# Three pairs of PSUM banks for row products, y positions loaded first, and projections in blocks of four steps

**Profile.** The page is one execution under the profiler, slowest core; times in us unless marked ns, Lnnn a source line. Parts: engine busy times, 40 slices in busy tenths (PEclk is TensorE's granted clock), DMA queues, the critical chain, the costliest instruction groups (busy, mean ns, idle before and its releaser), DMA issues.

```text
span 989.1 us, 24497 instructions
## 1 busy us (share of the span) xinstructions
PE 798.1 (81%) x9542; PEld 475.4 (48%) x9542; DVE 722.4 (73%) x998; ACT 571.1 (58%) x757; POOL 406.7 (41%) x452
## 2 busy tenths in 40 slices
PE   3979889225969934898898898898898898898895
PEld 3534458213449922454554554454454454454453
DVE  4687734106937683889889889889889889889885
ACT  3201334002143344778778778778778778778773
POOL 6200001000010035665665665665675675576530
PEclk9998898757989976999999999999999999999999
DMA  5000040241005486577577688577688687678650
GB/s 217 12 0 1 0 86 22 28 87 14 1 1 159 114 241 198 159 211 228 170 204 237 169 210 229 170 204 233 172 207 226 177 204 232 174 200 231 178 151 12
DMA packets 96882, 142.70 MB, mean 144 GB/s; under 512 B 42672, under 2 KB 80912, under 8 KB 92256
## 3 DMA queue, kind: packets, MB, share of 16 engines
q1 hardware_dynamic: 84096, 114.43, 42.2%
q0 software_dynamic: 12448, 25.35, 9.4%
q10 hardware_dynamic: 288, 2.21, 0.6%
HBM read 108.90 MB, written 14.68 MB: 125 GB/s over the span
## 4 chain that ended last, share of the span: by engine, by line
PE 61%; DVE 20%; DMA 6%; issue 5%; SPq 3%; ACT 2%; DVEq 1%; ACTq 0%
PE PS L1027 58%; DVE regW L966 5%; DVE X L763 4%; DVE regH L918 4%; DVE regL L966 3%; PE PS L1251 2%; PE PS L1150 1%; DMA X<-in_x 1%; DVE X L766 1%; DVE stats L767 1%; SPq L341 1%; ACT PAD L516 1%; DMA mix_swap<-regU 1%; DMA regW<-y_swap 1%; DMA u_swap<-regU 1%
## 5 line engine op out<-in xcount | busy, mean ns | idle before, releaser
L465 POOL DMA_INDIRECT regW<-patch_table,regW x384 | 370.6, 965 | 132.5 <-issue 107.3
L1027 PE MATMUL PS<-regL 64*128 64x384 f32 x1152 | 238.9, 521 | 40.8 <-DMA regW<-taps 16.7
L966 DVE SCALAR_TENSOR_TENSOR regW<-regW,PS 128x768 f32<-128x768 f32 x192 | 178.6, 951 | 59.3 <-PE PS L1027 59.0
L966 DVE SCALAR_TENSOR_TENSOR regL<-regL,PS 128x768 f32<-128x768 f32 x192 | 177.2, 951 | 46.7 <-PE PS L1027 45.1
L650 ACT ACTIVATE regL<-regW,spc 128x768 f32<-128x768 f32 x192 | 169.8, 926 | 48.3 <-DMA regW<-positions 32.8
L650 ACT ACTIVATE regW<-regW,spc 128x768 f32<-128x768 f32 x192 | 172.5, 925 | 29.5 <-DMA regW<-positions 20.5
L1027 PEld LDWEIGHTS PS<-regL 64*128 64x128 f32 x1152 | 93.5, 186 | 126.9 <-DVE regW L966 43.1
L1027 PE MATMUL PS<-PAD,taps 128*128 128x512 f32 x224 | 105.1, 628 | 13.3 <-ACT PAD L516 12.6
L1027 PE MATMUL PS<-regL,regW 64*128 64x384 f32 x384 | 79.2, 517 | 43.3 <-DVE regW L966 21.6
L1027 PE MATMUL PS<-regL,spc 128*32 128x128 f32 x2560 | 110.4, 277 | 0.4 <-DVE regL L966 0.4
L1027 PEld LDWEIGHTS PS<-regL,spc 128*32 128x32 f32 x2560 | 80.4, 109 | 52.4 <-issue 51.8
(11 more groups left out here) (120 smaller groups left out, 816.3 us busy)
## 6 DMA issues: line engine op xcount, KB each, us to landing
regW<-positions SPq DMA_DIRECT2D x32, 1536.0 KB, 7.1
regL<-positions SPq DMA_DIRECT2D x64, 288.0 KB
patch_table<-regL SPq DMA_DIRECT2D x35, 256.0 KB, 3.1
regW<-patch_table,regW POOLq DMA_INDIRECT x384
regL<-positions SPq DMA_DIRECT2D x64, 96.0 KB
regW<-taps SPq DMA_DIRECT2D x64, 88.0 KB
regL<-taps SPq DMA_DIRECT2D x32, 160.0 KB
regL<-taps SPq DMA_DIRECT2D x32, 144.0 KB
```

Of the source, the lines that this page charges most:

```text
L465: eng.indirect_dma_start(G[:, u, q * 128:(q + 1) * 128], None, table_d, bass.IndirectOffsetOnAxis(ap=slot[:, u, q:q + 1], axis=0)).then_in ...
L966: eng.scalar_tensor_tensor(out=e, in0=e, scalar=1.0, in1=PS[:, 2 * v:2 * v + 2, 0:GN], op0=ALU.min, op1=ALU.mult).then_inc(z_ready, 1)
L1027: return eng.matmul(out, lhsT, rhs, start=start, stop=stop)
```

**Old kernel.**

| what | value |
|---|---|
| time, median of 3 | 989.45 us (989.06 to 989.61) |
| the profiled execution | 990.92 us, span 989.1 us |
| PE busy, whole span | 798.1 us (81%) |
| DVE busy | 722.4 us (73%) |
| ACT busy | 571.1 us (58%) |
| POOL busy | 406.7 us (41%) |
| DVE product of a step (L966), regW / regL | 192 x 951 ns / 192 x 951 ns |
| ACT y hat (L650), regL / regW | 192 x 926 ns / 192 x 925 ns |
| ACT x distances (L637) | 32 x 1568 ns |
| DVE sum of corners (L918) | 64 x 1508 ns |
| DVE weighing of corners (L915) | 64 x 953 ns |
| POOL indirect DMA (L465) | 384 x 965 ns |
| PEld idle before projections from regL / regW | 51.8 / 52.3 us, ended by issue |

**Computes.**

```python
def deform_conv(x, offset, w, b):          # K = 9 taps, 32 channels
    ys = base_y + ky[None, :, None, None] + off[:, :, 0]
    xs = base_x + kx[None, :, None, None] + off[:, :, 1]
    sampled = bilinear_gather(x, ys, xs)   # four corners, each with its weight
    out = jnp.einsum('bckhw,ock->bohw', sampled, w.reshape(w.shape[0], C, K))
    return out + b[None, :, None, None]
...
offset = conv2d(dsc, off_w, off_b)
dc = deform_conv(dsc, offset, dc_w, dc_b)
nhwc = dc.transpose(0, 2, 3, 1)
m = nhwc.mean(-1, keepdims=True)
v = nhwc.var(-1, keepdims=True)
ln = (nhwc - m) * jax.lax.rsqrt(v + EPS) * ln_g + ln_b
attn = jax.nn.sigmoid(ln.transpose(0, 3, 1, 2))
return dsc * attn
```

**Patch.** Row products get three pairs of banks (0 to 5), so PE makes the rows of step s + 3 when the product of step s has been taken. The two accumulators become one, bank 6, and the next tile's first projection waits for the copy of the last tile's result. Bank 7 holds both the turned gathered sums and the normalisation. `BLK` goes from 2 to 4: PE makes rows in four steps, then projects four. In the DMA queue the y positions of a tile come first, on a wait of their own, then the windows, then the x positions. The small ACT and DVE pieces of the normalisation and of the gate move to other steps. In the diff, hunks that touch only the branch not taken are left out.

```diff
@@ -61,7 +61,7 @@
 PAIRS = T // 2
 WIN_DMAS = 7
 RROWS = TOP + H + 1
-BLK = 2
+BLK = 4
 NHAT = 8
 LEAD = 4
 IMAGES_AT = (11, 15, 19, 23)
@@ -385,11 +385,11 @@
             eng.wait_ge(pos_stored, 16 * (PB - 1))
             def load(t, u):
-                eng.wait_ge(rows_done, (t - 1) * NS)
-                load_x(t, u)
-                load_rows(t, u)
                 eng.wait_ge(e_ready, (t - 1) * NS)
                 load_y(t, u)
+                eng.wait_ge(rows_done, (t - 1) * NS)
+                load_rows(t, u)
+                load_x(t, u)
             eng.wait_ge(flag_ready, 1)
             with eng.If(eng.value_load(near_flag[0:1, 0:1], min_val=0, max_val=1) > 0):
@@ -606,7 +606,7 @@
                 eng.wait_ge(acc_done, t + 1)
                 copy(A.rearrange("p (r t n) -> p r t n", r=2, t=2)[:, :, u, :],
-                     PS[:, 4 + u, 0:256].rearrange("p (r n) -> p r n", r=2)).then_inc(acc_copied, 1)
+                     PS[:, 6, 0:256].rearrange("p (r n) -> p r n", r=2)).then_inc(acc_copied, 1)
             def square(p):
                 eng.wait_ge(cen_done, p + 1)
@@ -654,7 +654,7 @@
                 eng.wait_ge(turned, t + 1)
                 if not first:
                     eng.wait_ge(acc_done, t)
-                copy(Sth, PS[:, 6, 0:GBLK * 128]).then_inc(sth_copied, 1)
+                copy(Sth, PS[:, 7, 0:GBLK * 128]).then_inc(sth_copied, 1)
             def mixed_tile(i, u, pair=2, last=False):
@@ -663,19 +663,15 @@
                 eng.wait_ge(ys_loaded[u], (i + 1) * 16)
                 for s in range(NS):
                     y_step(t, u, s, first)
-                    if s == 0 and not first:
+                    if s == 3 and not first:
                         copy_turned(t - 1, pair == 0)
-                    if s == 0 and u == 0 and pair == 2:
+                    if s == 4 and u == 0 and pair == 2:
                         gate_log(i - 2)
-                    if s == 1 and u == 1 and pair:
-                        square(i - 1)
-                    if s == 2 and u == 0 and pair == 2:
+                    if s == 6 and u == 0 and pair == 2:
                         gate_value(i - 2)
                     if s == 5 and u == 1 and pair:
-                        log_variance(i - 1)
-                    if s == 6 and u == 1 and pair:
-                        inverse_deviation(i - 1)
-                    if s == 8 and not first:
+                        square(i - 1)
+                    if s == 7 and not first:
                         if u == 1 and pair:
                             eng.wait_ge(cen_done, i)
                         copy_acc(t - 1, 1 - u)
@@ -683,8 +679,12 @@
                         x_distances(t + 1, 1 - u, i + 1 + u)
                     if s == 9 and not last:
                         x_hats(t + 1, 1 - u)
-                    if s == 11 and u == 1 and pair:
-                        gate_exponent(i - 1)
+                    if s == 9 and u == 1 and pair:
+                        log_variance(i - 1)
+                    if s == 10 and u == 1 and pair:
+                        inverse_deviation(i - 1)
+                    if s == 1 and u == 0 and pair == 2:
+                        gate_exponent(i - 2)
             x_distances(0, 0, 1)
@@ -699,9 +699,10 @@
                         mixed_tile(i, u)
                 mixed_tile(PAIRS - 1, 0)
                 mixed_tile(PAIRS - 1, 1, last=True)
+                copy_turned(T - 1)
+                gate_exponent(PAIRS - 2)
                 gate_log(PAIRS - 2)
                 gate_value(PAIRS - 2)
-                copy_turned(T - 1)
                 copy_acc(T - 1, 1)
                 square(PAIRS - 1)
                 log_variance(PAIRS - 1)
@@ -959,7 +960,7 @@
                 t = i * 2 + u
                 for s in range(NS):
-                    v = s % 2
+                    v = s % 3
                     e = hat_of(u, s)
                     eng.wait_ge(e_ready, t * NS + s + 1)
                     eng.wait_ge(rows_done, t * NS + s + 1)
@@ -969,7 +970,7 @@
                         weigh_chunk(t, i, u, s // 4)
                     if s in (3, 6):
                         sum_chunk(t, u, s // 5)
-                    if u == 1 and pair and s == 4:
+                    if u == 1 and pair and s == 7:
                         normed(i - 1)
                     if u == 0 and pair == 2 and s == 8:
                         gate(i - 2)
...
...
@@ -1219,7 +1221,7 @@
                     else:
                         j = s % WJ
                         weights, points = win2[half, u, j * 128:(j + 1) * 128], xs_b[half, u, TAPS * 128:XN]
-                    ins = mm(PS[:, 2 * (s % 2) + h, 0:GN], weights, points)
+                    ins = mm(PS[:, 2 * (s % 3) + h, 0:GN], weights, points)
                 ins.then_inc(rows_done, 1)
             def project(t, u, s):
@@ -1230,7 +1232,7 @@
                         part = (kx + s) % 2
                         for b in range(DB):
                             at = C * (2 * part + b)
-                            ins = mm(PS[at:at + C, 4 + u, 0:128], dn("dcr", tap * C, (tap + 1) * C),
+                            ins = mm(PS[at:at + C, 6, 0:128], dn("dcr", tap * C, (tap + 1) * C),
                                      hat_of(u, s)[:, b, kx * 128:(kx + 1) * 128], s == 0 and kx < 2, s == NS - WJ - 1 and kx > 0)
                 else:
                     j = s % WJ
@@ -1238,7 +1240,7 @@
                         h, kx = n % 2, n // 2
                         tap = 3 * h + kx
                         at = C * (n % 3)
-                        ins = mm(PS[at:at + C, 4 + u, 128:256], dn("dcr", tap * C, (tap + 1) * C),
+                        ins = mm(PS[at:at + C, 6, 128:256], dn("dcr", tap * C, (tap + 1) * C),
                                  hat_of(u, s)[:, h, kx * 128:(kx + 1) * 128], j == 0 and n < 3, j == WJ - 1 and n in (3, 4))
                 ins.then_inc(z_used, 1)
@@ -1248,18 +1250,25 @@
                 if not first:
                     eng.wait_ge(sth_copied, t)
                 for n in range(GBLK):
-                    ins = eng.transpose(PS[:, 6, n * 128:(n + 1) * 128], Smh[:, u, n * 128:(n + 1) * 128], ident)
+                    ins = eng.transpose(PS[:, 7, n * 128:(n + 1) * 128], Smh[:, u, n * 128:(n + 1) * 128], ident)
                 ins.then_inc(turned, 1)
             def project_gathered(t, u):
                 eng.wait_ge(sth_copied, t + 1)
-                mm(PS[64:96, 4 + u, 128:256], dn("dcg", 0, C), Sth[:, 0:128], False, True)
+                mm(PS[64:96, 6, 128:256], dn("dcg", 0, C), Sth[:, 0:128], False, True)
                 for n in range(GBLK):
-                    ins = mm(PS[96:128, 4 + u, 128:256], dn("dcg", n * 64 + C, (n + 1) * 64), Sth[:, n * 128:(n + 1) * 128],
+                    ins = mm(PS[96:128, 6, 128:256], dn("dcg", n * 64 + C, (n + 1) * 64), Sth[:, n * 128:(n + 1) * 128],
                              n == 0, n == GBLK - 1)
                 ins.then_inc(acc_done, 1)
-            def center(p, first=False):
+            def center(p, copied):
+
+                eng.wait_ge(acc_copied, 2 * p + 2)
+                eng.wait_ge(sth_copied, copied)
+                mm(PS[:, 7, 0:256], k("c1"), A[:, 0:256], True, False)
+                mm(PS[:, 7, 0:256], k("c2"), A[:, 256:512], False, True).then_inc(cen_done, 1)
+
+            def center_all(p, first=False):
                 eng.wait_ge(acc_copied, 2 * p + 2)
                 if not first:
                     eng.wait_ge(y_ready, p)
@@ -1276,25 +1285,27 @@
                 for lo in range(0, NS, BLK):
                     for s in range(lo, lo + BLK):
                         eng.wait_ge(z_ready, t * NS + s + 1)
-                        if s + 2 < NS:
-                            rows(t, u, s + 2, i + 1)
+                        if s + 3 < NS:
+                            rows(t, u, s + 3, i + 1)
                         elif not last:
-                            rows(t + 1, 1 - u, s + 2 - NS, i + 1 + u)
-                    if lo == 0 and pair:
-                        eng.wait_ge(acc_copied, t - 1)
+                            rows(t + 1, 1 - u, s + 3 - NS, i + 1 + u)
+                    if lo == 0 and (pair or u):
+                        eng.wait_ge(acc_copied, t)
                     for s in range(lo, lo + BLK):
                         project(t, u, s)
                     if lo + BLK == 8:
+                        if u == 1 and pair:
+                            eng.wait_ge(y_ready, i)
                         turn_gathered(t, u, pair == 0 and u == 0)
-                        if u == 0 and pair:
-                            center(i - 1, pair == 1)
+                    if lo + BLK == 4 and u == 1 and pair:
+                        variance(i - 1)
+                    if lo + BLK == NS and u == 0 and pair:
+                        center(i - 1, t + 1)
                 project_gathered(t, u)
-                if u == 0 and pair:
-                    variance(i - 1)
```

(20 more changed lines are left out.)

**Effect.** Run time went up by 5.9%.

The changed kernel takes 1048.97 us (median of 4, 1045.67 to 1050.71) where the kernel before takes 989.53 us: a ratio of 1.0594, 95% interval 1.0562 to 1.0626. It is 59 us slower.

A forecast was written before the change was run, and what follows sets the result against it. DVE's own work, 15.9 us per tile, was taken as the bound, not expected in full. A tile at 16.9 us, 1.7 us less than before, over 32 tiles saves 54 us: 935 us, range 912 to 964 us.

The forecast's parts named there:

- The x distances may wait for them for one or two microseconds: On ACT, per tile: x positions now come last in the queue, so their distances may wait 1 to 2 us.
- a gain of 2.7 us: Per tile, if DVE never waits: 32 x 2.7 = 86 us less, 903 us for the kernel.
- The y load, issued before the x load and the windows, should end ACT's wait at the start of a tile: DMA queue and ACT: moving the y load first ends ACT's wait for y positions, 51.0 us, 1.7 us per tile.
- Blocks of four halve the switches between row products and projections. Both act on the path: PE: blocks of four and three bank pairs both shorten the path, where DVE waits 2.8 us per tile for row products.
- I put a tile at 16.9 us: Tile of the last layer: 1.7 us less than before, over 32 tiles 54 us, giving 935 us.
- The floor of 15.9 us: DVE's own work per tile, 0.856 x 18.6 us, taken as what bounds a tile after the change.
- The strongest way to the other side: ACT's chain: waits for x positions, single accumulator and bank 7 outweigh gains; tile 0.5 us longer, 1005 us; slower had chance 0.08.
- The shared bank ties the turning to the normalisation on DVE: Bank 7: sharing it makes turning and DVE's normalisation depend on each other, a reason against the full gain; no size given.

**Why the prediction was wrong.**

I forecast 935 us, 54 us faster; the kernel takes 1049 us, 59 us slower.

**The main cause is the order of the loads.** The x positions went behind the y positions and the windows in one DMA queue. With the old order put back alone the changed kernel took 981.8 us instead of 1049.0; with the new order alone the kernel before took 1040.2 us instead of 990.1. In the changed kernel with blocks of two the order is worth 1046.3 - 954.4 = 92 us.

**"The x distances may wait for them for one or two microseconds": right mechanism, wrong size, and the wrong kind of sum.** The wait is 3.7 us per tile (112.0 us in 30 tiles). I put it down as one item to set against a gain of 2.7 us. But it closes a loop: x positions landed, 6.3 us of ACT to the last y hat, y load, windows, x load, x positions landed after another 15.1 us. A loop doesn't subtract from what the other engines gain. It sets the tile, about 21 us, as long as the others need less. Blocks of two instead of four moved the looped kernel by 3 us and the kernel with the old order by 27 us. The numbers for the loop were there in the trace of the kernel before:

```profile
612.25 1.58 ACT L637 ACTIVATE regL<-regL,spc 128x1536 f32<-128x1536 f32 x1
...
619.76 0.94 ACT L650 ACTIVATE regL<-regW,spc 128x768 f32<-128x768 f32 x1 [2.09 <-DMA regW<-positions]
```

The x load was issued at 605.1 us and the x distances started at 612.3 us without a wait for it, while the y positions, last in the queue, had landed only when ACT's wait for them ended at 619.8 us. The same bytes in another order put the x positions at that place, some 15 us after the first issue, and ACT's 6 us come on top.

**"The y load, issued before the x load and the windows, should end ACT's wait at the start of a tile": right and worth nothing.** ACT's 51.0 us of waiting for y positions went to none, and 112.0 us of waiting for x positions came. In the changed kernel the DMA engines were at 0.95 of their share over the 15 us from the y load to the landing of the x positions. A transfer that is moved up there moves the others back: with the windows, 0.55 MB, behind the x positions instead of ahead of them, the x distances started 12.3 us after the y load instead of 14.7 us. The Trainium skill, DMA: Bandwidth & Descriptors, section "Queues, rings and completion order", says that a DMA engine takes the descriptors of one ring in the order in which they were put there; the trace agrees, with x positions that land 7.0 us after the last x load was issued, behind 2.1 MB of y positions and windows.

**"Blocks of four halve the switches between row products and projections. Both act on the path" (both: they and the third pair of banks): for the blocks the sign was wrong.** With the old order of loads, blocks of four took 981.8 us and blocks of two 954.4 us. The three pairs of banks, the single accumulator and the moved pieces together gained 36 us with blocks of two (990.1 to 954.4); blocks of four gave 27 of them back. No run has the third pair of banks alone, so the 36 us can't be shared out among the three. A longer block saves little: two blocks of two steps, each 1.49 us of rows and 0.79 us of projections, take 4.6 us, and one block of four took 2.89 + 1.45 = 4.3 us, when nothing waits. That is 0.2 us for each of three blocks, some 0.7 us per tile. Against it stand PE's waits for products, the last ones of a block in the tile that I followed, which rose from 0.95 to 2.0 us per tile, and a granted clock of 0.97 to 0.98 in place of 1.00, by an estimate (PE's busy time times what was missing of the clock) another 0.4 us per tile. The sum, 1.05 + 0.4 - 0.7 = some 0.8 us, comes to what a tile lost: 18.5 against 17.7 us. The clock's part is worked out and was not tried by itself.

**"I put a tile at 16.9 us": not reached even with the order mended.** It is 18.5 us with blocks of four and 17.7 us with blocks of two, against 18.8 us before (the mean of 31 tiles; the prediction had 18.6 us from one pair). The floor of 15.9 us was DVE's busy time and holds: with blocks of two DVE was busy for 90% of 17.7 us, 16.0 us.

**"The strongest way to the other side": it named the wait for x positions and still made it too small.** It had a tile 0.5 us longer than before and 1005 us. A tile became 2.1 us longer.

**"The shared bank ties the turning to the normalisation on DVE": seen, but not a cause.** DVE's wait for ACT ahead of the normalisation was 70.7 us, and PE's wait for that piece 37.7 us. With the old order of loads put back alone DVE's wait went to 7.8 us, with the bank still shared. It was the late x positions handed on.

**What to carry to other kernels.**

Before loads are put in a new order, add up when each lands with the DMA full, and compare it with when it is wanted: the load that is wanted first must be issued first, and one that engines wait for a little may still be in the right place. Follow a new wait round until it meets the event that starts it; if it does, the sum of that loop is a floor for the time of a tile, and gains on other engines don't count against it. With a deeper buffer, try small portions of work on the engine that fills it before large ones: here, with three pairs of banks, blocks of two beat blocks of four by 27 us.

**What the runs showed of the hardware.**

The granted clock of TensorE fell with idle time, here with that of the loop. Stretches of the changed kernel (PE busy is the second number):

```profile
622.00:624.00 2.00, 0.14 (x8) 0.00 (x0) 0.00 (x0) 2.00 (x3) 1.39 (x3) 1.00 0.11 33
624.00:626.00 2.00, 0.00 (x0) 0.00 (x0) 0.40 (x2) 2.00 (x5) 1.70 (x2) 0.73 0.21 66
626.00:628.00 2.00, 1.67 (x7) 1.01 (x7) 2.00 (x4) 2.00 (x4) 1.39 (x3) 0.50 0.55 125
...
632.00:634.00 2.00, 2.00 (x56) 1.81 (x55) 2.00 (x3) 1.13 (x2) 1.70 (x2) 1.00 1.01 285
```

PE had stood still from 622.14 to 626.33 us, waiting for the normalisation. The clock went from 1.00 (2.4 GHz) to 0.50 (1.2 GHz), and four row matmuls that take 0.92 us elsewhere took 1.65 us. After PE had been busy from 626.33 us on, it was back at 1.00 in the stretch from 632 us. The Trainium skill, TensorE: Matmul & The Clock Gate, section "What's actually happening", says that the slow clock is the default and activity lifts it; these rows agree. It is not the cause of the loss: the kernel before with the new order of loads had nearly as long a tile, 20.7 us, at a granted clock of 1.00 in every stretch from 400 to 900 us.

The clock fell without the loop too. In the changed kernel with the old order of loads put back, PE waited 0.40 us and then 1.38 us for products of DVE, and the clock fell:

```profile
633.82 1.22 PE L1029 MATMUL PS<-regL,regW 64*128 64x384 f32 x4 [1.38 <-DVE regW L967]
```

```profile
634.00:636.00 2.00, 2.00 (x24) 1.09 (x28) 1.70 (x3) 1.09 (x2) 1.62 (x2) 0.58 0.14 39
```

48 projections that take 1.52 us elsewhere took 2.79 us there. With the old order and blocks of two, and in the kernel before, the clock was 1.00 in every stretch from 400 to 900 us, though there, too, PE waited for DVE for up to 1.4 us at a time.
